# Moving ternary quantisation and the values' projection between two neighbouring blocks of a two-layer kernel

## The diff under test

In the projections' block GpSimd quantises the row blocks 0 to 7 of w2 where it did 0 to 3; the other eight are quantised within the feed-forward, at the steps 0, 1, 3, 4, 6, 7, 9 and 10, where before one was done at each of the steps 0 to 11. The values are projected in the feed-forward, ahead of the steps 2 and 5, into the PSUM bank `TURN`; their weights' halves (`wqkv_hi`, `wqkv_lo`) therefore live on into that block. ScalarE instead of VectorE copies the core's own rows (`xqh`, `xql`). VectorE computes the low half of each rotated unit right behind its turn. The loads on SyncE are as before.

```diff
--- before.py
+++ after.py
@@ -1390,7 +1390,6 @@
         own_copied = m.sem("pj_own_copied")
         proj, mults, turned, hi_done, lo_done = (m.sem("pj_" + n) for n in ("proj", "mults", "turned", "hi_done", "lo_done"))
         picked, k_kept, q_kept = m.sem("pj_picked"), m.sem("pj_k_kept"), [m.sem(f"pj_q_kept{i}") for i in range(2)]
-        v_mm = m.sem("pj_v_mm")
         w_high, w_low = m.sem("pj_w_high"), m.sem("pj_w_low")
         zeroed = m.sem("pj_zeroed")
 
@@ -1431,6 +1430,8 @@
             for c in range(DC):
                 act.wait_ge(m.wqkv_loaded[c], 16)
                 act.activation(w_hi[:, c, :], m.wqkv[:, c, :], ACT.Copy, scale=WS).then_inc(w_high, 1)
+            act.activation(m.xqh[:, :, :].rearrange("p c (k s) -> p c k s", s=OWN), own(m.xh), ACT.Copy).then_inc(own_copied, 1)
+            act.activation(m.xql[:, :, :].rearrange("p c (k s) -> p c k s", s=OWN), own(m.xl), ACT.Copy).then_inc(own_copied, 1)
             for n in range(UN):
                 act.wait_ge(turned, n + 1)
                 act.activation(half[:, n, 0, :], rot[:, n % 2, :], ACT.Copy).then_inc(hi_done, 1)
@@ -1441,11 +1442,6 @@
             for n in range(2 * QB):
                 act.wait_ge(picked, KP + n + 1)
                 act.activation(q_kept_at(n, 0), q_picked(n, 0), ACT.Copy).then_inc(q_kept[0], 1)
-            for i in range(2):
-                act.wait_ge(v_mm, i + 1)
-                act.activation(m.vg[:, 4 * i:4 * i + 4, :, 0:HD],
-                               m.bank[:, 6 + i, :].rearrange("p (j h e) -> p j h e", j=4, e=HD), ACT.Copy,
-                               scale=1.0 / (XS * WS))
 
         @block.vector
         def _(dve):
@@ -1453,8 +1449,6 @@
                 dve.wait_ge(w_high, c + 1)
                 dve.scalar_tensor_tensor(w_lo[:, c, :], m.wqkv[:, c, :], WS, w_hi[:, c, :], ALU.mult,
                                          ALU.subtract).then_inc(w_low, 1)
-            dve.tensor_copy(m.xqh[:, :, :].rearrange("p c (k s) -> p c k s", s=OWN), own(m.xh)).then_inc(own_copied, 1)
-            dve.tensor_copy(m.xql[:, :, :].rearrange("p c (k s) -> p c k s", s=OWN), own(m.xl)).then_inc(own_copied, 1)
 
             def turn(n):
                 b = n % 2
@@ -1484,14 +1478,9 @@
                 dve.tensor_tensor(half[:, n, 1, :], rot[:, n % 2, :], half[:, n, 0, :], ALU.subtract).then_inc(lo_done, 1)
 
             quantise(dve, m, 0)
-            turn(0)
-            turn(1)
-            low(0)
-            low(1)
-            turn(2)
-            low(2)
-            turn(3)
-            low(3)
+            for n in range(UN):
+                turn(n)
+                low(n)
             dve.wait_ge(zeroed, 2)
             for n in range(2 * QB):
                 dve.wait_ge(picked, KP + n + 1)
@@ -1503,7 +1492,7 @@
             for b in range(2):
                 pool.memset(q[(1 - b) * ROWS:(2 - b) * ROWS, b], 0.0).then_inc(zeroed, 1)
             pool.wait_ge(zeroed, 2)
-            for n in range(DC):
+            for n in range(2 * DC):
                 quantise_down(pool, m, n)
 
         @block.tensor
@@ -1516,15 +1505,6 @@
                     mm = split_product(pe, m.bank[:, bank, at], w_hi[:, c, ws], w_lo[:, c, ws], xs[0][:, c], xs[1][:, c],
                                        c == 0, c == DC - 1)
                 return mm
-
-            def values(i):
-                for j in range(4):
-                    tok = slice(i * TT + j * P, i * TT + (j + 1) * P)
-                    for c in range(DC):
-                        ws = slice(V_AT, WN)
-                        mm = split_product(pe, m.bank[:, 6 + i, j * P:(j + 1) * P], m.xh[:, c, tok], m.xl[:, c, tok],
-                                           w_hi[:, c, ws], w_lo[:, c, ws], c == 0, c == DC - 1)
-                mm.then_inc(v_mm, 1)
 
             def pick_k(n):
                 u, pair = divmod(n, PAIRS)
@@ -1565,11 +1545,7 @@
                 if n < RING:
                     pe.wait_ge(mults, K_UNITS)
                 pick_k(n)
-            values(0)
-            for n in range(QB):
-                pick_q(n)
-            values(1)
-            for n in range(QB, 2 * QB):
+            for n in range(2 * QB):
                 pick_q(n)
 
 
@@ -1582,6 +1558,8 @@
     HALF_U, HALF_W = len(MU) // 2, len(WU) // 2
     JOINED_AT, HANDED_AT = 1, 13
     QUANTISED_AT = (0, 3, 7)
+    DOWN_AT = (0, 1, 3, 4, 6, 7, 9, 10)
+    VALUES_AT = (2, 5)
     LEAD, SPREAD = 16, 18
     TURN_AT, LOW_AT = SPREAD + 1, SPREAD + 2
     ctx = ExitStack()
@@ -1599,6 +1577,7 @@
         qt = m.qs[:, :, :, :, :].rearrange("p g r h q -> p g r (h q)")
         loaded, b2_loaded, far_loaded = m.sem("tf_loaded"), m.sem("tf_b2_loaded"), m.sem("sa_far_loaded")
         sc_done, max_done = m.sem("sa_sc_done"), m.sem("sa_max_done")
+        v_mm, v_kept = m.sem("tf_v_mm"), m.sem("tf_v_kept")
         up_done, gelu_done, hi_done, lo_done = (m.sem("tf_" + n) for n in ("up_done", "gelu_done", "hi_done", "lo_done"))
         down_done, biased, sig_done = (m.sem("tf_" + n) for n in ("down_done", "biased", "sig_done"))
         st_done, exp_done, pv_done = m.sem("sw_st_done"), m.sem("sw_exp_done"), m.sem("sw_pv_done")
@@ -1665,6 +1644,12 @@
                     act.wait_ge(down_done, f - 1)
                 act.wait_ge(gelu_done, f + 1)
                 act.activation(hh[:, f % 2, :], h[:, f % 2, :], ACT.Copy).then_inc(hi_done, 1)
+                if f in VALUES_AT:
+                    i = VALUES_AT.index(f)
+                    act.wait_ge(v_mm, i + 1)
+                    act.activation(m.vg[:, 4 * i:4 * i + 4, :, 0:HD],
+                                   m.bank[:, TURN, :].rearrange("p (j h e) -> p j h e", j=4, e=HD), ACT.Copy,
+                                   scale=1.0 / (XS * WS)).then_inc(v_kept, 1)
                 if f == HANDED_AT:
                     high_maxima(act, m, 0, TURN)
             for i in range(QJ):
@@ -1692,8 +1677,8 @@
                 if f >= 2:
                     pool.wait_ge(down_done, f - 1)
                 pool.tensor_tensor(hl[:, f % 2, :], h[:, f % 2, :], hh[:, f % 2, :], ALU.subtract).then_inc(lo_done, 1)
-                if f + DC < FC:
-                    quantise_down(pool, m, f + DC)
+                if f in DOWN_AT:
+                    quantise_down(pool, m, 2 * DC + DOWN_AT.index(f))
 
         @block.vector
         def _(dve):
@@ -1780,6 +1765,17 @@
                                        start=(f == 0 and k == 0), stop=(f == FC - 1 and k == 1))
                 mm.then_inc(down_done, 1)
 
+            def project_values(i):
+                if i:
+                    pe.wait_ge(v_kept, i)
+                for j in range(4):
+                    tok = slice(i * TT + j * P, i * TT + (j + 1) * P)
+                    for c in range(DC):
+                        ws = slice(V_AT, WN)
+                        mm = split_product(pe, m.bank[:, TURN, j * P:(j + 1) * P], m.xh[:, c, tok], m.xl[:, c, tok],
+                                           m.wqkv_hi[:, c, ws], m.wqkv_lo[:, c, ws], c == 0, c == DC - 1)
+                mm.then_inc(v_mm, 1)
+
             def maxima(u):
                 g, r, s = MU[u]
                 if u < HALF_U:
@@ -1844,7 +1840,10 @@
 
             up(0)
             for f in range(FC):
+                if f in VALUES_AT:
+                    project_values(VALUES_AT.index(f))
                 if f == HANDED_AT:
+                    pe.wait_ge(v_kept, 2)
                     turn_maxima(pe, m, 0, TURN)
                 if f + 1 < FC:
                     up(f + 1)
@@ -2024,13 +2023,13 @@
             m.up_quantised, m.down_quantised = m.sem("up_quantised"), m.sem("down_quantised")
             m.above = sb("above", [P, 2, D], F16, late)
             m.stage = sb("stage", [P, STAGE_RING, DC, D], F32, late)
+            m.wqkv_hi = sb("wqkv_hi", [P, DC, WN], F16, late)
+            m.wqkv_lo = sb("wqkv_lo", [P, DC, WN], F16, late)
             m.qs = sb("qs", [P, HKV, NB, REP, QT], F16, late)
             m.ks = sb("ks", [P, PAIRS, T], F16, late)
             with ExitStack() as staged:
                 m.wqkv = sb("wqkv", [P, DC, WN], F32, staged)
                 m.wqkv_loaded = [m.sem(f"wqkv_loaded{c}") for c in range(DC)]
-                m.wqkv_hi = sb("wqkv_hi", [P, DC, WN], F16, staged)
-                m.wqkv_lo = sb("wqkv_lo", [P, DC, WN], F16, staged)
                 m.cos1, m.sin1 = (sb(n, [P, T], F32, staged) for n in ("cos1", "sin1"))
                 m.cosq, m.sinq = (sb(n, [P, QN], F32, staged) for n in ("cosq", "sinq"))
                 m.k_units = sb("k_units", [P, 1], F32, staged)
```

## The computation

```python
def absmean_quant(w):
    scale = jnp.mean(jnp.abs(w))
    mask = (jnp.abs(w) >= scale * 0.7).astype(w.dtype)
    return jnp.sign(w) * mask

xn = _layernorm(x)
# attention: T = 1024 tokens, D = 512, 32 query heads, 8 key/value heads of 16, causal, RoPE
q, k, v = xn @ wq.T, xn @ wk.T, xn @ wv.T
s = softmax(mask(rope(q) @ rope(k).T / 4)) @ v @ wo.T
# feed-forward: 512 -> 2048 -> 512 with ternary weights
h = gelu(xn @ absmean_quant(w1).T + b1)
g = silu(h @ absmean_quant(w2).T + b2)
x = x + s * g
```

## Baseline

| | |
|---|---|
| median of 3 runs | 732.69 us (732.45 to 732.95) |
| profiled execution, its own time | 728.67 us |
| its span on the slowest core (core 0) | 726.9 us |
| spans of the eight cores | 717.2 to 726.9 us |
| busy over the span | PE 80%, DVE 67%, ACT 48%, POOL 48% |
| `project_qkv` (first and last instruction, core 0) | 517.8 to 561.9 us |
| `attention_and_ffn`, first instruction | 562.1 us |
| last low half of the feed-forward on POOL | 642.6 us |

### Profiler output for the unedited kernel

How to read it: one execution, slowest core, us unless ns; L and a number is a source line. 1 busy time by engine, 2 the same in 40 slices (tenths; PEclk the granted TensorE clock), 3 DMA queues, 4 the chain that set the end, 5 groups by cost and what they waited for, 6 DMA issues and landing times. The chain is left out here.

```text
span 726.9 us, 11633 instructions; the slowest of 8 cores (717.2 to 726.9 us)
## 1 busy us (share of the span) xinstructions
PE 579.8 (80%) x4477; PEld 362.7 (50%) x4477; DVE 486.4 (67%) x734; ACT 349.0 (48%) x464; POOL 352.5 (49%) x261
## 2 busy tenths in 40 slices
PE   0499659999999999599989898561778566679996
PEld 0477347776677777333545454341447333334453
DVE  5599878999687888303599798864883545467423
ACT  1542338878687777205344444452524311144773
POOL 0344475344366450061168999953691899700000
PEclk9889869999999999999999999975599878889999
DMA  7594089999999995282035444413910520010000
GB/s 236 153 304 165 16 198 277 305 310 326 315 312 323 328 329 206 92 191 113 19 102 173 145 147 145 142 57 95 323 60 1 192 89 1 0 60 2 3 3 30
DMA packets 42909, 114.28 MB, mean 157 GB/s; under 512 B 7651, under 2 KB 8547, under 8 KB 38368
## 3 DMA queue, kind: packets, MB, share of 16 engines
q1 hardware_dynamic: 33888, 87.81, 37.5%
q0 software_dynamic: 8960, 25.67, 12.2%
HBM read 97.20 MB, written 19.43 MB: 160 GB/s over the span
## 5 line engine op out<-in xcount | busy, mean ns | idle before, releaser
L660 POOL DMA_INDIRECT ex_xg<-rows_scratch,m_tokens x64 | 97.6, 1525 | 93.2 <-PE bank L798 72.5
L737 DVE SCALAR_TENSOR_TENSOR ex_wl<-m_ex_stage,ex_wh 128x2048 f16<-128x2048 f32 x32 | 73.4, 2293 | 20.6 <-ACT ex_wh L681 20.6
L1706 DVE TENSOR_REDUCE m_mx<-bank 128x1 f32<-128x512 f32 (+2 forms) x96 | 49.9, 554 | 47.1 <-PE bank L1801 24.3
L62 PE MATMUL bank<-ex_xT,ex_wh 128*128 128x256 f16 x256 | 70.6, 276 | 1.3 <-issue 0.8
L64 PE MATMUL bank<-ex_xT,ex_wl 128*128 128x256 f16 x256 | 70.6, 276 | 0.0
L63 PE MATMUL bank<-ex_xT,ex_wh 128*128 128x256 f16 x256 | 70.6, 276 | 0.0
L961 POOL DMA_INDIRECT la_parts<-y_scratch,m_slots x48 | 59.8, 1246 | 14.0 <-issue 13.6
L681 ACT ACTIVATE ex_wh<-m_ex_stage 128x2048 f16<-128x2048 f32 x32 | 60.9, 1902 | 2.8 <-PEq L239 2.8
L1681 ACT ACTIVATE m_stage<-bank 128x1024 f32<-128x1024 f32 (+3 forms) x64 | 40.9, 649 | 20.9 <-PE bank L1821 13.5
L62 PE MATMUL bank<-ex_wh,ex_hh 128*128 128x512 f16 x128 | 48.6, 380 | 0.3 <-DVE ex_hl L753 0.3
L64 PE MATMUL bank<-ex_wh,ex_hl 128*128 128x512 f16 x128 | 48.6, 380 | 0.0
(11 more groups left out here) (298 smaller groups left out, 1583.9 us busy)
## 6 DMA issues: line engine op xcount, KB each, us to landing
m_ex_stage<-in_WE SPq DMA_DIRECT2D x34, 1024.0 KB, 10.8
y_scratch<-ex_y SPq DMA_DIRECT2D x32, 512.0 KB, 10.5
la_side<-in_w1T SPq DMA_DIRECT2D x8, 512.0 KB, 5.9
la_side<-in_w2T SPq DMA_DIRECT2D x8, 512.0 KB, 5.9
m_stage<-in_w1T SPq DMA_DIRECT2D x4, 1024.0 KB, 10.9
m_stage<-in_w2T SPq DMA_DIRECT2D x4, 1024.0 KB, 12.0
m_x<-in_x SPq DMA_DIRECT2D x8, 256.0 KB, 6.3
rows_scratch<-ln_xt SPq DMA_DIRECT2D x8, 256.0 KB, 2.2
```

The lines of the kernel that those rows point to most:

```text
L62: pe.matmul(out, w_hi, x_hi, start=start, stop=False, **kw)
L660: pool.indirect_dma_start(xg[:, t % XR, :], None, m.rows_dram, bass.IndirectOffsetOnAxis(ap=m.tokens[:, at:at + 1], axis=0), **bound).then ...
L737: dve.scalar_tensor_tensor(wl[:, i % WR, :], stage[:, i % SR, :], WS, wh[:, i % WR, :], ALU.mult, ALU.subtract).then_inc(w_lo, 1)
L1706: dve.tensor_reduce(to, m.bank[:, max_bank(u), 0:n], AX.X, ALU.max).then_inc(max_done, 1)
```

## Timing with the edit

Slower: a run takes 1.3% more time than it did.

The changed kernel took 742.94 us (median of 4 runs, 740.41 to 744.5) against 732.82 us of the kernel before beside it: ratio 1.0134, 95% interval 1.0105 to 1.0163, 10.1 us slower. Medians and ratios in this document leave out executions in which one die ran at a lower granted clock, which took up to 60 us longer.

What follows compares the result with a forecast made beforehand. GpSimd, working in order, was taken to pace the feed-forward: +17 us for a late low half, -17 for four quantisations fewer, +8 for waits gave +8 us, so 740 us, range 731 to 748, slower 0.79.

Steps and rivals of the forecast that it cites:

- What bounds the feed-forward: Feed-forward before the change: GpSimd sets the pace with a low half and a quantisation at nearly every step, 4.95 us a lap.
- When the piece lands: Third piece of w2, needed at step 0, loaded behind sixteen row copies: landed at 581.2 us, shifted by 2 to 583.3.
- The low half of step 1: GpSimd in the feed-forward, behind step 0's late quantisation: at about 588 us instead of 571.35, 17 us late.
- The projections' block: GpSimd's four added quantisations end it at about 564 us, not 562.1; TensorE's saving is lost, the feed-forward begins 2 us later.
- What comes back: Feed-forward: seven quantisations left instead of eleven, 17 us back; waits for TensorE and VectorE at five steps without one cost 8 us.
- What the values cost: TensorE's 96 matmuls at 68 ns, 6.6 us, taken out of the projections and added to the feed-forward.
- The way to the other side: TensorE and VectorE closely follow the feed-forward's stall; steps without quantisation cost 1 us or less: 728 us; faster 0.13.
- Behind the feed-forward: After the feed-forward the attention is unchanged, so none of the 8 us loss is given back there.

## Afterwards

### Why the prediction was right, and which terms were off

740 us was forecast (731 to 748, slower at 0.79), and the kernel took 742.94 us, 10.1 us more than before. The main cause is one wait that the change added: at step 0 of the feed-forward GpSimd now quantises a row block of the third 1 MB piece of w2, which isn't there yet, and everything behind it on that engine stands (14.1 us on the slowest core, 13.0 to 15.2 on the others). With only that load issued early, in the projections' block, the changed kernel fell from 1.0134 to 0.9942 of the kernel before; the same edit in the kernel before moved nothing (1.002, 0.997 to 1.007).

- **What bounds the feed-forward.** The forecast said GpSimd's laps of a low half and a quantisation, 4.95 us. Right: with the quantisation put back where it was and the values left in the feed-forward, the laps stayed 4.95 us up to step 3, with 48 more matmuls on TensorE at step 2.
- **When the piece lands.** The forecast took the landing from the trace before, 19.1 us after the block's start (581.2 - 562.1), because the queue's order wasn't changed: behind sixteen small copies that take 11.2 us to issue. Right: it was used 19.05 us after the start on the slowest core (589.46 - 570.41). That the two agree to 0.1 us is luck, since over the eight cores it was 17.9 to 20.3 us. The low half of step 1 was forecast 17 us late in all; on the median core it came 3.2 + 14.0 = 17.2 us late. That agreement is in part luck too: the forecast's own terms give 583.3 + 4.3 - 571.35 = 16.25, and rounding them up to 17 made good a part of what the term for the projections' block lacked.
- **The projections' block.** Forecast: 2 us longer, since GpSimd's eight quantisations end it and the values' removal saves nothing there. The mechanism was right: for its last 10.4 us no other engine runs. It became 3.2 us longer on the median core. The 564 us are 46.3 us from the block's start, and the median core has 46.2; the 2 us came from subtracting the block of the slowest core, 44.35 us, while the median core had 42.96. On that same core the block became 47.4 us, so there GpSimd's part was forecast 1.1 us too low.
- **What comes back.** Four quantisations fewer in the feed-forward, 4 x 4.28 = 17.1 us, was the forecast. From its start to its last low half the feed-forward took 78.4 us before and 84.6 after, so 78.4 + 14.0 - 17.1 + x = 84.6, which leaves x = 9.3 us for the steps at which GpSimd has nothing to quantise and waits; 8 was forecast, as an estimate, for five such steps, where there are four more than before (2, 5, 8 and 11). Of the 9.3, the values are 6.5: with them back in the projections' block the last low half came at 78.1 us. Counted the other way, with the values left in and only the standstill gone, the last low half came at 68.3 us, which leaves x = 7.0; 2.3 us of the 9.3 came of the standstill. The waits lie where the values are, in front of steps 3 and 6: on the slowest core of each kernel GpSimd waited 20.4 us in all for ScalarE's high halves, 11.9 before, and 7.8 us of the difference of 8.5 are the two waits below. POOL's timeline of the changed kernel, then its waits of this kind, and those of the kernel before from 572 us on (2.5 us of its 11.9 lie ahead of that):

```profile
598.72 0.67 POOL L1679 TENSOR_TENSOR tf_hl<-tf_h,tf_hh 128x256 f16<-128x256 f32 x1
603.27 0.67 POOL L1679 TENSOR_TENSOR tf_hl<-tf_h,tf_hh 128x256 f16<-128x256 f32 x1 [3.88 <-ACT tf_hh L1646]
...
615.80 0.67 POOL L1679 TENSOR_TENSOR tf_hl<-tf_h,tf_hh 128x256 f16<-128x256 f32 x1
620.34 0.67 POOL L1679 TENSOR_TENSOR tf_hl<-tf_h,tf_hh 128x256 f16<-128x256 f32 x1 [3.88 <-ACT tf_hh L1646]
...
POOL tf_hl L1679 <- ACT tf_hh L1646: 20.4, 7, 3.9
...
POOL tf_hl L1694 <- ACT tf_hh L1667: 9.4, 2, 5.5
```

- **What the values cost.** The forecast had 96 matmuls at 68 ns, 6.6 us. The 68 ns were too high for them: they are the mean of a window that also holds wider matmuls, and in the kernel before the two lots of 48 took 2.8 and 2.7 us on the slowest core, 5.5 in all. That 6.5 us showed when they alone were moved back, where 3 to 6 had been expected after the result, is therefore no confirmation of the 6.6. They stand on TensorE ahead of the first matmuls of the next step, just where GpSimd has no quantisation to hide them; and part of them ran at the slower clock: on the slowest core of the changed kernel the two lots took 4.0 us each, and over the eight cores the two together took 5.6 to 8.0 us. The windows over the first and the second lot have a granted clock of 0.71 and 0.80 (2.4 GHz is 1.00, 1.2 GHz is 0.50); the matmuls of the first lot follow each other after 0.10 us at its start and after 0.05 at its end:

```profile
597.00:602.00 5.00, 5.00 (x58) 4.88 (x57) 1.07 (x2) 0.60 (x1) 2.30 (x3) 0.71 0.00 0
615.00:620.00 5.00, 5.00 (x57) 4.50 (x56) 0.65 (x2) 1.22 (x3) 1.47 (x2) 0.80 0.00 0
...
597.14 0.31 PE L62 MATMUL bank<-m_wqkv_hi,m_xhl 128*128 128x128 f16 x1
597.24 0.31 PE L63 MATMUL bank<-m_wqkv_lo,m_xhl 128*128 128x128 f16 x1
...
600.02 0.22 PE L63 MATMUL bank<-m_wqkv_lo,m_xhl 128*128 128x128 f16 x1
600.07 0.22 PE L64 MATMUL bank<-m_wqkv_hi,m_xhl 128*128 128x128 f16 x1
```

- **The way to the other side.** It was that TensorE and VectorE follow closely behind the standstill, 728 us. They didn't: the 9.3 us above are the waits for them. Yet the change is good without the standstill: with the third piece loaded early the changed kernel was faster than the one before, by 0.6% (0.2 to 1.0%). With the values moved but the quantisation left where it was it was faster by 0.8% (0.3 to 1.2%), so no run shows that moving the quantisation gains anything on top; that move alone with the early load wasn't tried.
- **Behind the feed-forward.** The forecast gave nothing back there, and that held: 85.9 us before, 85.3 after.

What ScalarE's copies of the rows and the low halves behind the turns did by themselves wasn't tried. They lie in the projections' block ahead of GpSimd's end, which sets the block, so a gain of theirs can't show in the changed kernel. With the quantisation put back GpSimd no longer ends that block, and the 5.6 us by which it then was shorter hold what they do beside what the values do.

The Trainium skill, "DMA: Bandwidth & Descriptors", in its "Rules for kernel authors", says to issue a DMA early, compute, and wait on its semaphore late. The runs agree: issued within the projections' block, the piece landed in 5.0 us under GpSimd's quantisations, and nobody waited for it.

### What to carry to other kernels

When work moves to an earlier step, look up what that step reads and when it lands: a ring of buffers that nobody waited for there can become the critical wait, with the queue's order unchanged. The landing can be read from the trace before as an offset from the block's start: 19.1 us there, 17.9 to 20.3 on the cores of the changed kernel. Work taken out of a block is worth nothing there when another engine is made to end the block; and work put into a block paced by an in-order engine is hidden only at the steps at which that engine is busy.

### What the runs showed of the hardware

GpSimd's quantisation slows while VectorE quantises. DVE's and POOL's timelines of the changed kernel:

```profile
604.55 1.28 DVE L1325 TENSOR_SCALAR m_w<-m_stage,m_thr 128x2048 f16<-128x2048 f32 x1
605.87 2.35 DVE L1327 SCALAR_TENSOR_TENSOR m_w<-m_stage,m_thr,m_w 128x2048 f16<-128x2048 f32 x1
...
603.92 2.38 POOL L1338 TENSOR_SCALAR m_w<-m_stage,m_thr 128x512 f16<-128x512 f32 x1
606.27 3.38 POOL L1339 TENSOR_SCALAR m_above<-m_stage,m_thr 128x512 f16<-128x512 f32 x1
```

The same two operations take 1.57 us each with VectorE still. The 2.6 us that they lose together are three quarters of VectorE's 3.6 us of quantising. The Trainium skill, "GPSIMD Engine Reference", "Key points", says that GpSimd shares its SBUF interfaces with VectorE, with contention for VectorE instructions in a 2-port mode or with two SBUF inputs; this trace agrees for VectorE's second operation, which reads two SBUF tiles (`m_stage` and `m_w`); which mode the first one ran in, no run here shows. It didn't matter for the forecast, since the kernel before pays it as well: its lap to step 3 was 7.59 us instead of 4.95.
